# Gathering more ids between two passes of a graph network kernel, and loading the first kept rows earlier

## The chip, the cores and the metric

One core of a Trainium2 chip runs the whole program. The metric is the device time of one launch in microseconds (us). The median of the runs shown is compared, and the profile describes one further execution.

## What is computed

The input is a table `x` of 100000 nodes with 64 channels and a list of 25000 edges (`src`, `dst`, sorted by `dst`). Four graph layers follow one another, and each ends with `x = layernorm(x + layer(x))`. Cut to the two layers that matter here:

```python
# layer 0: messages over the edges, summed per dst node
z = concat([x[dst], x[src], edge_attr])
msg = sigmoid(z @ W_f + b_f) * softplus(z @ W_s + b_s)
x = layernorm(x + relu(x + segment_sum(msg, dst)))
# layer 1: attention over the edges, softmax per row = src
xp = (x @ W.T).reshape(n, 8, 8)
e = leaky_relu(src_score[row] + dst_score[col])
ex = exp(e - segment_max(e, row)[row])
out = segment_sum(xp[col] * (ex / segment_sum(ex, row)[row]), row)
x = layernorm(x + out)
```

Layers 2 (a graph convolution) and 3 (min, max, mean and deviation per node, then a gated update) work on every node and on the same edges.

## The kernel before

Edges are worked in chunks of 512 (`CH`), three chunks to a round (`W`, the index `g`), 17 rounds (`ROUNDS`). 25000 edges fill 49 chunks, so rounds 0 to 15 have three real chunks and round 16 has one. A chunk's rows are fetched or written by four indirect DMAs of 128 rows each, all of them issued by GpSimd (POOL in the profile). POOL issues a gather or a scatter in about 1 us, and it runs its program in the written order.

The stages up to the change's end, in order of time:

1. **Sort and lists.** VectorE sorts the edges by `dst` and by `src`, and eight lists of indices (`idx`) come out. Semaphore `s_idx` at 8 says that all are there.
2. **The pass `la`**, 17 rounds: the messages of layer 0, edge by edge in the given order, written to a table `M` (`mm_sem`). POOL gathers both ends of each edge for it (`edge_ends`). In the same rounds VectorE and ScalarE also compute the node rows that no edge touches (`d1_centre` and what follows it) and SyncE (SP) writes them to the table `T` (`dense1_out`, `s_d1o`).
3. **The pass `l0`**, 17 rounds: POOL gathers the messages in the order of `dst` (`messages`, line 915, tile `eca`), the engines sum them with a masked scan and normalise, POOL scatters the new rows to `T` (`rows_new`, line 926, tile `ot`). For round i the order on POOL is `messages(i + 1)`, then `rows_new(i)`. `messages(0)` waits for all of `M` (line 953), and what follows it for `s_d1o` (line 956).
4. **The pass `l1`**, 17 rounds: POOL gathers for each edge, in the order of `src`, the row of its own node and the row of its `dst` node from `T` (`gathers1`, line 964, tile `gat`). The second gather needs the `dst` id of each edge in that order, and these ids (`dli`, the first half of the tile `idxo`) are themselves gathered by four indirect DMAs a chunk (`dst_rows`, line 935). Tile `gat` has one buffer for each chunk of a round, so `gathers1(i)` waits until ScalarE has packed the chunk of round i - 1 (`pack`) and VectorE has copied its flag (lines 970 and 971). A round's result goes to a table `H1` by SP (`l1_out`, line 729, `h1_sem`).
5. **The kept rows.** Some rows of `H1` (the last edge of each run) belong in `T`. SP loads a chunk of `H1` into one of six places in `eca` (`kept_rows_in`, line 718, `KB` is 6), POOL scatters it to `T` (`kept_rows_out`, line 979, four DMAs a chunk, 49 chunks), and only after the last one has landed does the pass over all nodes (layers 2 and 3) begin.

The order on POOL around the change, lines 949 to 954 and 985 to 993:

```python
            pool.wait_ge(s_idx, 8)
            for i in range(DFIRST):
                dst_rows(i)
            for g in G:
                pool.wait_ge(mm_sem[g], 16 * ROUNDS)
            messages(0)
...
            for i in range(ROUNDS):
                gathers1(i)
                if DFIRST <= i + 1 < ROUNDS:
                    dst_rows(i + 1)
            for g in G:
                pool.wait_ge(L1.gat[g], 128 * rounds_of(g))
            for c in EDGE_CHUNKS:
                kept_rows_out(c)
```

`DFIRST` is 5: the ids of rounds 0 to 4 are gathered ahead of the pass `l0` (60 DMAs), the ids of round 5 and later in the pass `l1`, each one round ahead (136 DMAs: twelve for each of the rounds 5 to 15, four for round 16).

On SP the pass `l1` is a loop of `l1(i)`: load the mask of round i + 1 once VectorE is past its last scan of round i (`l1_in`, line 724), then write the rows of round i. After round 15 (line 744) it waits until all of these writes have landed, loads chunks 0 to 5 of the kept rows, writes the rows of round 16 (`l1_out(ROUNDS - 1)`, line 748) and then loads chunks 6 to 48, each as soon as its place in `eca` has been scattered.

In the rounds of `l1` VectorE runs six scans of 64x512 for the segment maximum and six for the sums. The scan at line 1391 of chunk 0 (written to `sc`, the first scan of a round) marks the round below.

Of the kernel before, what the change touches and what calls it, by code (L numbers as in the profile page):

```python
# [53 lines left out]
ROUNDS = -(-E // (W * CH))  # L54
# [3 lines left out]
EW = 2 * C + 5  # L58
SETS = 6
FIRST = 2 * W  # L60
DFIRST = 5
NTV = -(-E // P)
SF = 256
SN = P * SF
# [84 lines left out]
def gnn_kernel(nc, x, src, dst, ea128, ea4, node_vec, Wf, bf, Ws, bs, W1, a_src, a_dst, W2, b2,  # L149
               W3, We, be, Wpre, bpre, Wpost, bpost, Wih, bih, Whh, bhh,  # L150
               k_mats, k_idx, k_sign, out, T, X3, H1, H3, EC, KD, MK, CN):
    with ExitStack() as ctx:
# [190 lines left out]
        def par_sems(name, width=W):  # L343

            return [sem(f"{name}{g}") for g in range(width)]
# [48 lines left out]
        h1_sem = par_sems("s_l1_h1")  # L394
# [195 lines left out]
        def over_rounds(eng, body, last=ROUNDS, peel=1):  # L590

            for i in range(peel):
                body(i)
            with eng.Fori(peel, last) as i:
                body(i)

        @block.sync
        def _(sp):
# [7 lines left out]
            def after(steps, i, name, g=0):  # L606
                hold(steps.sem, steps.at(i, name, g))
# [81 lines left out]
            def rows_of(table, i, g):  # L689
                return table[bass.ds((W * i + g) * P, P), :].rearrange("p (t k) -> p t k", t=4)  # L690
# [24 lines left out]
            def rows_at(table, c):  # L715
                return table[bass.ds(c * P, P), :].rearrange("p (t k) -> p t k", t=4)

            def kept_rows_in(c):
                b = c % KB
                if c >= KB:  # L720
                    sp.wait_ge(kept_out[b], 64 * (c // KB))
                sp.dma_start(kept[b], rows_at(H1, c)).then_inc(kept_in[b], 16)

            def l1_in(i):
                for g in G:
                    after(L1.dve, i - 1, "num", g)
                    load_mask(L1, g, 1, i)

            def l1_out(i):
                for g in G:  # L730
                    after(L1.act, i, "out", g)
                    after(L1.dve, i, "flag", g)
                    sp.dma_start(rows_of(H1, i, g), ot[:, g, :, :]).then_inc(h1_sem[g], 16)

            def l1(i):
                l1_in(i + 1)
                l1_out(i)
            l1_in(0)
            for h in range(2):
                sp.wait_ge(s_eat_act, h + 1)  # L740
                sp.dma_start(EAT[:, h * HT * P:(h + 1) * HT * P].rearrange("k (j q) -> j k q", q=P),
                             sc[3][0:HT, h, :].rearrange("j (k q) -> j k q", k=4)).then_inc(s_eat, 16)
            over_rounds(sp, l1, ROUNDS - 1)
            for g in G:
                sp.wait_ge(h1_sem[g], 16 * (ROUNDS - 1))
            for c in EDGE_CHUNKS[:KB]:
                kept_rows_in(c)
            l1_out(ROUNDS - 1)
            for c in EDGE_CHUNKS[KB:]:
                if c == W * (ROUNDS - 1):  # L750
# [111 lines left out]
        def _(pool):  # L862
# [24 lines left out]
            def gather_all(dest, table, index, done):  # L887
                pool.indirect_dma_start(out=dest, out_offset=None, in_=table,  # L888
                                        in_offset=bass.IndirectOffsetOnAxis(ap=index, axis=0)).then_inc(done, 16)
# [45 lines left out]
            def dst_rows(i):  # L935
                for g in G:
                    c = W * i + g
                    if not real(i, g):
                        continue
                    for t in range(4):  # L940
                        gather_all(dli[:, 4 * c + t:4 * c + t + 1], dst_r, idx[:, I_PERMS, 4 * c + t:4 * c + t + 1],
                                   s_dl_first if i < DFIRST else dl_sem[g])

# [5 lines left out]
# [3 lines that stand above are left out]
# [12 lines left out]
            def gathers1(i):  # L964
                for g in G:
                    c = W * i + g
                    if not real(i, g):
                        continue
                    if i:
                        pool.wait_ge(L1.act.sem, L1.act.at(i - 1, "pack", g))  # L970
                        pool.wait_ge(L1.dve.sem, L1.dve.at(i - 1, "flag", g))
                    for t in range(4):
                        gather_all(gat[:, g, t, 0:TW], T, idx[:, I_SRCC, 4 * c + t:4 * c + t + 1], L1.gat[g])
                    if i >= DFIRST:
                        pool.wait_ge(dl_sem[g], 64 * (i + 1 - DFIRST))
                    for t in range(4):
                        gather_all(gat[:, g, t, TW:2 * TW], T, dli[:, 4 * c + t:4 * c + t + 1].bitcast(U32), L1.gat[g])
# [6 lines left out]

            pool.wait_ge(s_dl_first, 64 * W * DFIRST)
# [4 lines that stand above are left out]
# [1583 lines left out]
```

## Time and profile before

| | us |
|---|---|
| median of 3 runs | 4809.06 |
| lowest, highest | 4806.28, 4811.72 |
| the profiled execution | 4795.22 |
| its span (first to last instruction) | 4793.4 |
| PE busy in the span | 2651.1 (55%) |
| DVE busy | 2586.3 (54%) |
| ACT busy | 2274.6 (47%) |
| POOL busy | 2673.8 (56%) |

No engine is busy for much more than half of the span, because the stages follow one another and lean on different engines. The busy time of POOL leaves out the 0.30 us that lie between two of its DMAs ("issue"), so a POOL at 77% in a stretch can be a POOL that never waits. Positions in time below are us from the start of the span.

### The profile page before, as it was taken

What the parts mean: (1) busy time and instruction counts of PE and PEld (TensorE: products, weight loads), DVE (VectorE), ACT (ScalarE), POOL (GpSimd) and SP (SyncE); (2) the same over time, 40 slices, a digit from 0 to 9 for tenths busy, and PEclk for the clock granted to TensorE, in tenths of its full rate; (3) what the DMA queues carried; (4) which work ended last, traced back from release to release, by engine and by line L of the source; (5) the groups of instructions that cost most, each with busy time, mean ns of one, the idle gap of its engine ahead of it and who ended that gap; (6) DMA issues with size and microseconds to landing.
All of it is one profiled execution on the core that took longest, in us unless ns stands there. A gap on an engine that the chain in (4) does not pass through costs nothing.

```text
span 4793.4 us, 43631 instructions
## 1 busy us (share of the span) xinstructions
PE 2651.1 (55%) x7624; PEld 1210.8 (25%) x7624; DVE 2586.3 (54%) x3979; ACT 2274.6 (47%) x4060; POOL 2673.8 (56%) x2573
## 2 busy tenths in 40 slices
PE   0344444544422222200787777887877876877776
PEld 0222231211111111100333333333333332323222
DVE  7677774333276555600565655566655643654554
ACT  0245552222233222300677777776777763655554
POOL 7778846777667777677321222212222207777775
PEclk9866665555555555555899999999999986988887
DMA  4344432222121112122122122222221213333331
GB/s 68 86 150 176 169 146 82 63 63 64 43 54 43 49 35 49 42 56 53 54 60 63 52 66 56 59 63 57 60 65 51 63 40 105 112 103 92 98 98 57
DMA packets 335414, 355.60 MB, mean 74 GB/s; under 512 B 204883, under 2 KB 221848, under 8 KB 335190
## 3 DMA queue, kind: packets, MB, share of 16 engines
q1 hardware_dynamic: 234946, 275.77, 18.7%
q0 software_dynamic: 81536, 78.21, 7.1%
q10 hardware_dynamic: 18836, 0.60, 0.3%
q8 instruction: 28, 0.46, 0.0%
q14 instruction: 68, 0.56, 0.0%
HBM read 254.59 MB, written 107.03 MB: 75 GB/s over the span
## 4 chain that ended last, share of the span: by engine, by line
PE 31%; POOL 21%; issue 17%; DVE 16%; ACT 10%; DMA 3%; ACTq 1%; DVEq 1%; SPq 0%; POOLq 0%
PE ps L1716 24%; POOL T L897 5%; POOL out L897 3%; POOL gat L888 3%; POOL d1x L888 3%; POOL d1x L892 3%; ACT ksign L2088 3%; POOL eca L888 3%; DVE sc L1071 3%; PE ps L1734 3%; DVE ksign L1059 2%; PE ps L1966 2%; DVE d1s L1086 1%; DVE d1o L1068 1%; DVE d1s L1115 1%
## 5 line engine op out<-in xcount | busy, mean ns | idle before, releaser
L888 POOL DMA_INDIRECT gat<-T,idx x588 | 591.3, 1006 | 1254.8 <-PE ps L1916 1056.6
L1716 PE MATMUL ps<-ksign,mats 128*128 128x512 f32 (+1 forms) x636 | 417.9, 756 | 141.9 <-DVE ksign L1068 99.0
L1740 PE MATMUL ps<-mats,ksign 64*128 64x64 f32 (+1 forms) x540 | 85.9, 305 | 736.9 <-DVE ksign L1059 736.9
L1059 DVE TENSOR_TENSOR ksign<-ps,ksign 128x512 f32<-128x512 f32 (+1 forms) x208 | 141.9, 688 | 605.1 <-ACT ksign L2088 604.0
L2088 ACT ACTIVATE ksign<-ps 128x512 f32<-128x512 f32 (+1 forms) x301 | 179.6, 597 | 519.6 <-PE ps L1716 279.2
L888 POOL DMA_INDIRECT sc<-in_x,idxo x288 | 325.7, 1131 | 88.8 <-issue 85.3
L1734 PE MATMUL ps<-mats,pk 128*128 128x128 f32 x536 | 118.6, 383 | 440.3 <-DVE pk L1059 241.5
L888 POOL DMA_INDIRECT d1x<-X,idx x196 | 206.4, 1053 | 182.7 <-DMA d1x<-H 123.2
L1740 PEld LDWEIGHTS ps<-mats,ksign 64*128 64x128 f32 (+1 forms) x540 | 63.4, 185 | 822.2 <-issue 618.2
L888 POOL DMA_INDIRECT eca<-M,idx x196 | 188.8, 963 | 126.0 <-issue 66.4
L897 POOL DMA_INDIRECT out<-ot,idx x196 | 206.8, 1055 | 87.0 <-issue 58.2
L888 POOL DMA_INDIRECT idxo<-in_dst,idx x196 | 219.6, 1120 | 59.7 <-issue 59.4
L1716 PE MATMUL ps<-ksign,dg 128*128 128x512 f32 x428 | 220.6, 597 | 52.8 <-DVE ksign L1059 52.8
L897 POOL DMA_INDIRECT T<-ot,idx x196 | 205.2, 1047 | 73.2 <-issue 53.9
L892 POOL DMA_INDIRECT d1x<-X,idx x196 | 209.9, 1071 | 59.8 <-issue 59.8
L897 POOL DMA_INDIRECT T<-eca,idx x196 | 193.1, 985 | 87.2 <-issue 58.2
L888 POOL DMA_INDIRECT gat<-T,idxo x196 | 195.6, 998 | 59.7 <-issue 59.1
L1716 PE MATMUL ps<-sf,mats 128*128 128x512 f32 (+1 forms) x368 | 225.9, 700 | 3.6 <-DVE sf L1068 0.4
L1059 DVE TENSOR_TENSOR ksign<-ksign 128x512 f32<-128x512 f32 (+1 forms) x185 | 125.0, 690 | 175.3 <-ACT ksign L2088 174.8
L1716 PEld LDWEIGHTS ps<-ksign,mats 128*128 128x128 f32 (+1 forms) x636 | 114.5, 207 | 385.8 <-issue 354.1
L1734 PEld LDWEIGHTS ps<-mats,pk 128*128 128x128 f32 x536 | 88.6, 197 | 462.9 <-issue 460.8
L1716 PE MATMUL ps<-lists,dg 128*128 128x512 f32 x400 | 204.2, 592 | 0.0
(454 smaller groups left out, 7439.2 us busy)
## 6 DMA issues: line engine op xcount, KB each, us to landing
mk<-MK SPq DMA_DIRECT2D x152, 256.0 KB, 3.5
T<-d1o SPq DMA_DIRECT2D x32, 805.7 KB
dn<-T SPq DMA_DIRECT2D x100, 257.8 KB
d1x<-in_x SPq DMA_DIRECT2D x32, 781.2 KB
out<-sc SPq DMA_DIRECT2D x100, 250.0 KB
M<-dn SPq DMA_DIRECT2D x51, 266.0 KB, 10.3
sc<-EAT SPq DMA_DIRECT2D x25, 512.0 KB
d1r<-RW SPq DMA_DIRECT2D x25, 512.0 KB, 3.8
```

The lines of the kernel that those rows point to most:

```text
L888: pool.indirect_dma_start(out=dest, out_offset=None, in_=table, in_offset=bass.IndirectOffsetOnAxis(ap=index, axis=0)).then_inc(done, 16)
L892: pool.indirect_dma_start(out=dest, out_offset=None, in_=table, in_offset=bass.IndirectOffsetOnAxis(ap=index, axis=0), bounds_check=bound, ...
L897: pool.indirect_dma_start(out=table, out_offset=bass.IndirectOffsetOnAxis(ap=index, axis=0), in_=source, in_offset=None, bounds_check=node ...
L1059: dve.tensor_tensor(out_, a, b, op).then_inc(done, 1)
L1068: dve.scalar_tensor_tensor(out=out_, in0=a, scalar=s, in1=b, op0=op0, op1=op1).then_inc(done, 1)
L1071: dve.tensor_tensor_scan(out=out_, data0=d0, data1=d1, initial=initial, op0=op0, op1=op1).then_inc(done, 1)
L1086: dve.reduce_sum(d1_sums(0, h), d1o_h[h], AX_X).then_inc(d1_dve.done("sum"), 1)
L1716: m = pe.matmul(dest, lhsT, rhs, start=(k == 0), stop=(k == len(parts) - 1))
L1734: m = pe.transpose(dest[:, blk[t]], a, ident)
L1740: m = pe.transpose(dest[:, rows * t:rows * (t + 1)], a[0:rows, blk[t]], ident[0:rows, 0:rows])
L1966: return pe.matmul(dest, lhsT, rhs, start=first, stop=final)
L2088: act.activation(*args, **kw).then_inc(name_done, 1)
```

## The change

`DFIRST` goes from 5 to 9: the ids of rounds 0 to 8 are gathered ahead of the pass `l0`. And SP no longer loads the kept rows of chunks 0 to 5 after round 15 of `l1` but after round 13 (`KEPT_AT` is 14), then runs rounds 14 and 15, and then goes on as before. POOL's order of scatters is unchanged.

```diff
-DFIRST = 5
+DFIRST = 9
+KEPT_AT = ROUNDS - 3
...
-            over_rounds(sp, l1, ROUNDS - 1)
+            over_rounds(sp, l1, KEPT_AT)
             for g in G:
-                sp.wait_ge(h1_sem[g], 16 * (ROUNDS - 1))
+                sp.wait_ge(h1_sem[g], 16 * KEPT_AT)
             for c in EDGE_CHUNKS[:KB]:
                 kept_rows_in(c)
+            for i in range(KEPT_AT, ROUNDS - 1):
+                l1(i)
             l1_out(ROUNDS - 1)
             for c in EDGE_CHUNKS[KB:]:
```

## Rows read from the trace of the kernel before

**Rows 1.** The page: the chain that ended last, by engine.

```profile
PE 31%; POOL 21%; issue 17%; DVE 16%; ACT 10%; DMA 3%; ACTq 1%; DVEq 1%; SPq 0%; POOLq 0%
```

**Rows 2.** Windows: length, busy us of PE, PEld, DVE, ACT, POOL, granted clock, DMA.

```profile
1382.00:1419.00 37.00, 10.36 (x37) 5.52 (x36) 26.84 (x43) 13.68 (x30) 24.87 (x25) 0.58 0.20 54
1739.00:1787.00 48.00, 11.78 (x37) 5.39 (x36) 27.15 (x44) 13.79 (x30) 36.99 (x37) 0.57 0.17 42
```

**Rows 3.** Groups of POOL in `l1`, 1269 to 1986.5: busy, mean ns, idle before.

```profile
L888 POOL DMA_INDIRECT gat<-T,idx x196 | 201.0, 1025 | 79.1 <-issue 55.5 <-ACT pk L2088 19.2 <-DMA T<-ot,idx 4.1
...
L888 POOL DMA_INDIRECT idxo<-in_dst,idx x136 | 143.5, 1055 | 41.4 <-issue 41.1 <-DVE ot L1382 0.3
```

**Rows 4.** Chain in order of time: first scan of rounds 1, 4, 6 and 15.

```profile
1344.51 1.28 DVE sc L1071
...
1455.94 1.28 DVE sc L1071
...
1547.95 1.28 DVE sc L1071
...
1978.05 1.28 DVE sc L1071
```

**Rows 5.** Id gathers ahead of `l0`: group, min/median/max ns; landing of all L888 gathers.

```profile
L888 POOL DMA_INDIRECT idxo<-in_dst,idx x60 | 76.1, 1268 | 18.3 <-issue 18.3
...
L888 POOL DMA_INDIRECT idxo<-in_dst,idx x60: 941/946/2380, 578.5 to 671.6; - x60
...
DMA to landing us min/median/max: 2.2/2.5/7.7
```

**Rows 6.** Timeline of POOL from the last of them to the first scatter of `l0`.

```profile
671.57 0.94 POOL L888 DMA_INDIRECT idxo<-in_dst,idx  x1 [0.30 <-issue]
732.16 2.18 POOL L888 DMA_INDIRECT eca<-M,idx  x1 [59.64 <-DMA M<-dn]
...
748.40 0.94 POOL L888 DMA_INDIRECT eca<-M,idx  x1 [0.30 <-issue]
756.58 0.94 POOL L888 DMA_INDIRECT eca<-M,idx  x1 [7.24 <-issue]
...
777.23 1.00 POOL L897 DMA_INDIRECT T<-ot,idx  x1 [5.85 <-ACT ot L2088]
```

**Rows 7.** Chain in order of time, last rounds of `la`: node rows' second sum.

```profile
606.35 3.46 DVE d1s L1115 x2
...
669.20 3.47 DVE d1s L1115 x2
...
733.52 3.46 DVE d1s L1115 x2
```

**Rows 8.** Timeline of DVE, first round of `l0`: flag of chunk 2, then scans.

```profile
754.56 0.17 DVE L1352 COPY ea4d<-eca 128x16 f32<-128x16 f32 x1 [3.86 <-DMA eca<-M,idx]
...
756.53 4.08 DVE L1071 TENSOR_TENSOR_SCAN sc<-mk,sc,ps 64x512 f32<-64x512 f32 x3 [1.73 <-DMA mk<-MK]
```

**Rows 9.** Waits of POOL, 756 to 1270 (`l0`): total, times, longest.

```profile
POOL T L897 <- ACT ot L2088: 14.3, 3, 7.0
```

**Rows 10.** Timeline of POOL, end of `l1` and the kept rows.

```profile
1984.69 1.37 POOL L888 DMA_INDIRECT gat<-T,idxo  x1 [0.30 <-issue]
2012.98 1.00 POOL L897 DMA_INDIRECT T<-eca,idx  x1 [26.91 <-DMA eca<-H]
...
2047.03 0.97 POOL L897 DMA_INDIRECT T<-eca,idx  x1 [1.17 <-DMA eca<-H]
```

**Rows 11.** Timeline of SP's queue in the same stretch.

```profile
2009.43 4.00 SPq L722 DMA_DIRECT2D eca<-H  x6
2042.23 1.51 SPq L733 DMA_DIRECT2D H<-ot  x3
2043.79 4.91 SPq L722 DMA_DIRECT2D eca<-H  x6
```

**Rows 12.** Groups of POOL, 2046.5 to 2267 (kept rows from chunk 6).

```profile
L897 POOL DMA_INDIRECT T<-eca,idx x172 | 167.3, 972 | 53.3 <-issue 51.2 <-DMA eca<-H 1.2 <-DMA T<-eca,idx 0.9
```

## The prediction

> **What bounds the kernel now.** The chain that ended last is shared out over all engines [rows 1], so a share of the whole says little, and I read it by stage. In `l1` two kinds of rounds stand side by side [rows 2]. In a 37 us window of the early rounds POOL is busy for 24.9 us with 25 DMAs, which with 0.30 us of issue each is 32.4 us: it has 4 to 5 us to spare. In a 48 us window of the late rounds it runs 37 DMAs in 37.0 + 11.1 = 48.1 us: no spare time at all, while VectorE, ScalarE and PE do the same work as before (27, 14 and 12 us). The groups of POOL say the same: in all of `l1` it waits 19.2 us for ScalarE's pack, and issues otherwise [rows 3]. The difference between the two kinds is the twelve id gathers of a round, which rounds 0 to 4 don't need.
>
> The marks of the rounds give the two periods [rows 4]. From round 1 to round 4 there are three rounds in 111.43 us, 37.14 each: the chain through ScalarE, PE and VectorE. From round 6 to round 15 there are nine in 430.10 us, 47.79 each: POOL. Everything before `l1` and after it isn't touched in its own work, so what counts there is when it starts.
>
> **Part 1, the id gathers removed from `l1`.** Rounds 5 to 8 lose their 12 id gathers, 48 in all. By POOL's own price in `l1` (1.055 busy + 0.30 issue = 1.36 us [rows 3]) that is 65 us less work on POOL, but the time can't fall by this much, as the other chain takes over at 37.14. The pattern that in the kernel before starts at round 4 (the first id gathers behind `gathers1(4)`) now starts at round 8. So rounds 8 to 15 after stand to each other like rounds 4 to 11 before; four rounds at 47.79 fall out and four at 37.14 come in. Gain: 4 x (47.79 - 37.14) = **42.6 us**. What covers the rest of the 65 us is the chain of the other engines; late next in rounds 5 to 8 is ScalarE's pack, for which POOL will wait as it does in rounds 1 to 4. The wait ahead of `l1` for the early ids and the per-chunk waits keep their form and are long met, at no cost.
>
> **Part 2, the same 48 gathers ahead of `l0`.** POOL ends its 60th at 672.5 and then stands still for 59.64 us, until the last write of `M` [rows 6]. The room is not quite enough. The price in this stretch is (76.1 + 18.3) / 60 = 1.573 us [rows 5], dearer than in `l1`, because the wide VectorE instructions of this pass hold some of the gathers (median 0.946, longest 2.38 us [rows 5]). 48 x 1.573 = 75.5, so they end near 748.3 instead of 672.8, and `messages(0)` starts 16.2 us later than 732.16. VectorE goes on with the same node rows until 741, so I take this price and not the bare 0.94 + 0.30 = 1.24, which would give 59.5 us, an end at 732.3 and no delay; these are the two ends.
>
> How much of the 16.2 us passes on? Queued behind the gathers are `messages(0)`, then the wait for the node rows (`s_d1o`, met at 756.3 [rows 6]), then `messages(1)`, then the scatters of round 0. `messages(0)` needs 12 x 1.25 = 15 us without VectorE beside it and ends at 763.3; its last rows land about 2.5 us later, the median landing of the gathers [rows 5] (in the kernel before, beside the writes of the node rows, it was 5.2 us from 749.34 to the flag of chunk 2 at 754.56 [rows 6, 8]). That puts the flag of chunk 2 at 765.8 to 768.5 instead of 754.56. Before, the three scans started at 756.53, set by the mask's load, and took 4.08 us, so the scan of chunk 2 began at 759.2 [rows 8]. After, it begins 1.4 us behind its flag (transposes), at 767.2 to 769.9: 8.0 us later, or 10.7. I take 8.0, since those writes have landed by then. The rest of round 0 and the first scatter [rows 6] go with it: 777.23 becomes 785.2. `messages(1)` ends by 779 and is hidden in front of that. From there POOL has hardly a wait in `l0`: 14.3 us in three pieces, 5.85 of them this first one [rows 6, 9]. So nothing takes the delay back, and `l1` starts **8.0 us** later. Ends: 0 and 16.2.
>
> Do the gathers slow the pass `la` beside them? Two of its rounds with the id gathers beside them took 669.20 - 606.35 = 62.85 us, two without them 733.52 - 669.20 = 64.32 [rows 7]. So no; what is left as a bound is 2 us for the two rounds.
>
> On the other side there is a rule that speaks against the change. The Trainium skill's page "SBUF — State Buffer", section "🔬 SBUF: two separate sides", says that a VectorE operation of certain kinds locks GpSimd out of a shared port, so that it cannot write the descriptors of its DMAs meanwhile, and gives about 620 ns alone against about 3100 ns overlapped for one DMA. By its 3100 ns for every one of the 48 the sum would be 149 us in place of 75.5, an estimate from that page, and the change would lose. The longest of 60 gathers here took 2.38 us and the median 0.946, so this case's trace agrees that some are held, and not that all are.
>
> **Part 3, the kept rows of chunks 0 to 5 loaded earlier.** POOL's last gather of `l1` ends at 1986.1, then it waits 26.91 us for the first kept rows, which SP issues only at 2009.43 [rows 10, 11]. After, they are in `eca` long before, and the 24 scatters start right behind the last gathers. But chunk 6 is loaded behind `l1_out(16)` in SP's order, before and after. That write is issued at 2042.23, the load at 2043.79, and POOL goes on at 2047.03 after 1.17 us of waiting: by then the 24 scatters were just done [rows 10, 11]. So the 26.91 us of idle POOL move from ahead of the 24 scatters to behind them, and chunk 6 starts as before, 5 us behind the end of round 16. **Gain 0** (ends: 0, and the 26.91 + 1.17 = 28.1 us of waiting, the latter only if chunk 6 were free to load). The 172 scatters from chunk 6 on run without a gap (53.3 us idle, 51.2 of them issue [rows 12]) and keep their length. The wait that is added on SP, for the writes of round 13, has `l1(14)` queued behind it: the mask of round 15, which is not issued before VectorE's last scan of round 14 anyway, more than a write's landing later. The six loads take 4.0 us of SP's queue [rows 11], in the same hole. Cost 0.
>
> **Sum.** -42.6 + 8.0 + 0 = -34.6 us. The profiled execution took 4795.22 (span 4793.4), which gives 4760.6 (span 4758.8). The median is 13.84 above it, and the difference carries over: 4809.06 - 34.6 = **4774.5**.
>
> **Rivals.**
> - *The delay passes on in full.* If landing or contention at the start of `l0` eats what the mask covered, all 16.2 us go through: -26.4, or 4782.7. For it: `messages(1)` and the scatters stand in one queue behind `messages(0)`. Against: chunk 2's rows lay 4.7 us in wait for its scan (754.56 to 759.2), and the writes that slowed their landing are over. Chance 0.10.
> - *No delay.* The held gathers fall together with what VectorE does anyway, or the first scatters catch up: -42.6, or 4766.5. Against: 20 gathers for each round of `la` is what the 60 show. Chance 0.08.
> - *The kept rows pay too.* If chunk 6 could be loaded without round 16, 28.1 us more: 4746.4. Against is the written order on SP. Chance 0.03.
> - *Slower: the id gathers starve beside the pass `la`.* The place is 672.8 to 741, the mechanism that each gather waits for a wide VectorE instruction to end. At the longest price seen, 2.38 + 0.30 = 2.68 us, 48 take 128.6 us and end at 801.4, 53 us behind my end; the delay of `l1` is 61 us and the sum +18.5, or 4827.6. It decides from 2.29 us a gather (an end at 782.9, a delay of 42.6). Against: the mean of 60 in the same surroundings is 1.573. This is the rule of the skill's page driven to its end. Chance 0.03.
> - *The four rounds don't quicken*, because something in the middle of `l1` other than the ids sets 47.79. Then only the delay is left: +8.0, or 4817.1. Against: in the late rounds POOL's issues fill the period to 0.3 us. Chance 0.03.
>
> **How the numbers follow.** My forecast has 0.73, the rivals 0.27. A measurement of this kernel tells about 0.2% (9.6 us) from no change. All cases with a gain beyond it: 0.94; the one within it is the last rival, 0.03; slower by more, 0.03. The range: below, no delay (4766.5) less the 1.17 us of wait on chunk 6 and the scatter of the runs (2.7, from the median to the highest), 4762.6, rounded to 4762; above, the full delay (4782.7) with the 2 us of `la` and the same 2.7, 4787.
>
> **What would show it.** In the changed profile: 108 id gathers ahead of `l0`, ending near 748; the idle time of 59.64 us gone and `messages(0)` starting there; the first scatter of `l0` near 785; the marks of the rounds of `l1` 37.1 us apart up to round 8 and 47.8 from round 10; 24 scatters straight behind the last gather of `l1`, and then about 25 us of waiting for `H1` rows in front of chunk 6. I am wrong if the gathers' mean ahead of `l0` is far from 1.57, if the rounds 5 to 8 are not at 37, or if chunk 6 comes sooner than 5 us behind the write of round 16.

## The result and the profile after

| us | before | after |
|---|---|---|
| median (4 runs each) | 4810.39 | 4772.2 |
| lowest, highest | 4806.28, 4816.55 | 4755.63, 4775.52 |
| span of the profiled execution | 4793.4 | 4753.8 |

The ratio is 0.9913, with a 95% interval of 0.9893 to 0.9933: 38.2 us by the medians, where 34.6 were forecast. The profiled execution of after is the fastest of its four runs, 39.6 us shorter in span than that of before. Where these 39.6 us lie is read stage by stage.

**Ahead of layer 0.** The group of POOL's id gathers from 577 to 752, then the timeline of POOL around their end (start, length, engine, line; in brackets the idle time before and what ended it):

```profile
L891 POOL DMA_INDIRECT idxo<-in_dst,idx x108 | 135.8, 1257 | 32.9 <-issue 32.6 <-DMA M<-dn 0.3
```

```profile
733.29 2.37 POOL L891 DMA_INDIRECT idxo<-in_dst,idx  x1 [0.30 <-DMA M<-dn]
...
747.23 0.94 POOL L891 DMA_INDIRECT idxo<-in_dst,idx  x1 [0.30 <-issue]
748.48 0.94 POOL L891 DMA_INDIRECT eca<-M,idx  x1 [0.30 <-issue]
...
777.81 0.94 POOL L891 DMA_INDIRECT eca<-M,idx  x1 [0.30 <-issue]
785.88 1.00 POOL L900 DMA_INDIRECT T<-ot,idx  x1 [7.13 <-ACT ot L2091]
```

There are 108 gathers at (135.8 + 32.9) / 108 = 1.562 us, and the 59.64 us of waiting for `M` [rows 6] are gone: `M` was complete while the gather at 733.29 stood next, and `messages(0)` starts only at 748.48, 16.3 us later than before. Of these 16.3 the first scatter of `l0` keeps 785.88 - 777.23 = 8.65. The timeline of VectorE shows how:

```profile
765.02 0.19 DVE L1355 COPY ea4d<-eca 128x16 f32<-128x16 f32 x1 [4.71 <-DMA eca<-M,idx]
765.12 0.16 DVE L1356 CAST idx<-eca 128x4 uint32<-128x4 f32 x1
765.19 4.07 DVE L1074 TENSOR_TENSOR_SCAN sc<-mk,sc,ps 64x512 f32<-64x512 f32 x3
```

All three scans now start behind the flag of chunk 2 (765.02), as VectorE's program has the three flags in front of them; before, they started with the mask at 756.53 [rows 8]. The difference is 8.66.

**Layer 1.** The chain in order of time, first scan of rounds 1, 4, 8, 9, 10 and 15, and two windows (length; busy us of PE, PEld, DVE, ACT, POOL; granted clock; DMA), one of an early and one of a late round:

```profile
1354.07 1.28 DVE sc L1074
...
1467.07 1.28 DVE sc L1074
...
1617.27 1.28 DVE sc L1074
...
1661.59 1.28 DVE sc L1074
...
1709.59 1.28 DVE sc L1074
...
1948.53 1.28 DVE sc L1074
```

```profile
1504.60:1542.20 37.60, 11.33 (x38) 5.67 (x36) 27.03 (x44) 13.79 (x30) 25.46 (x25) 0.59 0.21 53
1852.70:1900.70 48.00, 11.70 (x37) 5.38 (x36) 27.21 (x44) 13.78 (x30) 37.19 (x36) 0.57 0.28 59
```

Rounds 4 to 8 are (1617.27 - 1467.07) / 4 = 37.55 us apart, rounds 10 to 15 (1948.53 - 1709.59) / 5 = 47.79, to the digit the late period of before [rows 4]. The groups of POOL in the pass, against [rows 3]:

```profile
L891 POOL DMA_INDIRECT gat<-T,idx x196 | 205.3, 1047 | 98.5 <-issue 55.5 <-ACT pk L2091 33.3 <-DVE ot L1385 5.4
...
L891 POOL DMA_INDIRECT idxo<-in_dst,idx x88 | 92.6, 1052 | 26.8 <-issue 26.5 <-DVE ot L1385 0.3
```

48 of the 136 id gathers are gone, and POOL's waits for the pack and the flags grow from 19.2 to 38.7 us: the part of the removed work that the other chain takes over.

**The kept rows.** Timeline of POOL, last gather of `l1`, then scatters 1, 24 and 25; and SP's queue (the last two lines from a view that starts at 2000):

```profile
1955.17 1.39 POOL L891 DMA_INDIRECT gat<-T,idxo  x1 [0.30 <-issue]
1958.93 1.14 POOL L900 DMA_INDIRECT T<-eca,idx  x1 [2.37 <-DMA gat<-T,idxo]
...
1991.01 0.97 POOL L900 DMA_INDIRECT T<-eca,idx  x1 [0.30 <-issue]
2017.16 0.97 POOL L900 DMA_INDIRECT T<-eca,idx  x1 [25.18 <-DMA eca<-H]
```

```profile
1884.31 4.00 SPq L723 DMA_DIRECT2D eca<-H  x6
...
2012.72 1.53 SPq L734 DMA_DIRECT2D H<-ot  x3
2014.30 193.31 SPq L723 DMA_DIRECT2D eca<-H  x43
```

The six loads are issued at 1884.31 and the scatters follow the gathers with 2.37 us of waiting, but 25.18 us of it now stand ahead of chunk 6, whose load is issued behind the write of round 16 as before [rows 10, 11]. Chunk 6 starts 68.63 us behind the first scan of round 15; in the kernel before it was 2047.03 - 1978.05 = 68.98.

**The account.** Round 15 comes 29.5 us earlier, chunk 6 29.9, and the pass over all nodes 30.0 (its first load moves from 2267.67 to 2237.65). That pass, up to layer 3, is then 2.8 us shorter, and layer 3, from the first gather of its rows to its last scatter, takes 821.6 in place of 828.4: 6.8 more. Neither has a changed instruction, so 9.6 of the 39.6 us lie where nothing was changed. The two windows of layer 3, before and then after:

```profile
3955.60:4784.00 828.40, 612.70 (x1650) 242.18 (x1650) 422.27 (x550) 429.09 (x627) 622.13 (x587) 0.83 0.32 96
```

```profile
3922.80:4744.40 821.60, 614.11 (x1650) 242.88 (x1650) 422.36 (x550) 429.05 (x627) 621.15 (x587) 0.83 0.33 97
```

### The profile page after: what moved, and what is told of

The parts are those of the page before. It is cut to its first block, busy times and chain, and to the rows that moved or that the text cites. A ratio compares the mean times of both kernels' runs of the same rounds, so it can differ in the third digit from the quotient of the medians.

```text
span 4753.8 us, 43585 instructions
## 1 busy us (share of the span) xinstructions
PE 2651.6 (56%) x7624; PEld 1213.0 (26%) x7624; DVE 2588.5 (54%) x3979; ACT 2274.2 (48%) x4060; POOL 2687.1 (57%) x2573
## 4 chain that ended last, share of the span: by engine, by line
PE 31%; POOL 21%; DVE 17%; issue 16%; ACT 10%; DMA 4%; ACTq 1%; DVEq 1%; SPq 0%; POOLq 0%
PE ps L1719 25%; POOL T L900 5%; POOL eca L891 3%; POOL out L900 3%; POOL d1x L891 3%; POOL d1x L895 3%; DVE sc L1074 3%; PE ps L1737 3%; ACT ksign L2091 3%; POOL gat L891 2%; DVE ksign L1062 2%; PE ps L1969 2%; DMA T<-d1o 1%; DVE d1s L1118 1%; DVE d1s L1089 1%
## 5 line engine op out<-in xcount | busy, mean ns | idle before, releaser
L900 POOL DMA_INDIRECT T<-ot,idx x196 | 205.9, 1050 | 74.4 <-issue 54.2
## 6 DMA issues: line engine op xcount, KB each, us to landing
T<-d1o SPq DMA_DIRECT2D x32, 805.7 KB
```

The source lines that it names most:

```text
L900: pool.indirect_dma_start(out=table, out_offset=bass.IndirectOffsetOnAxis(ap=index, axis=0), in_=source, in_offset=None, bounds_check=node ...
```

## The experiments

The theory: each round whose ids are gathered early is worth the difference between POOL's period and the other chain's in `l1`; it costs what the gathers run over the free stretch ahead of `l0`; and the earlier loads of the kept rows are worth nothing, because chunk 6 stays behind round 16. The rivals: the kept rows pay a part; the gain beyond 34.6 us is the change's own; early ids always pay.

### The kept rows' part alone and left out

Ids only:

```diff
-KEPT_AT = ROUNDS - 3
+KEPT_AT = ROUNDS - 1
```

> The ids of nine rounds ahead of layer 0, kept rows loaded as before the change. My theory (part 3 is worth nothing, since chunk 6 stays behind the write of round 16 on SP): the same time as the changed kernel within 5 us, that is 36 to 40 us under the kernel before; chunk 6 is scattered from about 2017, after a wait of 1 to 2 us, and the wait of 26 us stands ahead of chunk 0 again. Rival (the kept rows pay a part of what came beyond my 34.6 us): 5 to 10 us slower than the changed kernel, with chunk 6 later than 2020.

Measured against the kernel before: 0.9929 (0.9915 to 0.9943), 29.7 us by the medians (4760.92 and 4790.58). Chunk 6 starts at 2022.48 behind 1.39 us of waiting, and 28.65 us stand ahead of chunk 0. From the first scan of round 15 (1953.90) to chunk 6 it is 68.58 us, against 68.63 in the changed kernel: the kept rows' part moves nothing. But two of the forecasts missed: the gain is 29.7 us and not 36 to 40, and chunk 6 is later than 2020, both as the rival had it. The place has another reason: this kernel's whole profile sits some 6 us later from the start of `l1` on. Already its pass `la`, with the same instructions, ends later: SP issues its last writes of messages from 738.30 on, against 729.04 in the changed kernel. Its layer 3 takes 838.5 us, and the execution that was profiled was the slowest of its six. The median is 8.5 us nearer to the kernel before than the changed kernel's was in another set of runs, so the times alone did not decide. It was run again below, beside the changed kernel.

Kept rows only:

```diff
-DFIRST = 9
+DFIRST = 5
```

> Only the six kept loads moved, DFIRST back at 5. My theory: 0 +- 3 us against the kernel before; POOL scatters chunk 0 right behind its last gather at 1986 and waits about 25 us ahead of chunk 6, which starts at 2047 +- 2. Rival (the kept rows pay): 5 us or more faster, chunk 6 well ahead of 2045.

Measured: 0.9999 (0.9990 to 1.0008), no change. POOL's timeline, scatters 1, 24 and 25:

```profile
1994.44 1.01 POOL L900 DMA_INDIRECT T<-eca,idx  x1 [2.30 <-DMA gat<-T,idxo]
...
2025.03 0.97 POOL L900 DMA_INDIRECT T<-eca,idx  x1 [0.30 <-issue]
2053.95 0.97 POOL L900 DMA_INDIRECT T<-eca,idx  x1 [27.94 <-DMA eca<-H]
```

The wait has moved from ahead of the first scatter to ahead of the 25th. The place was forecast at 2047; this execution had round 0 of `l1` 4.7 us later and round 15 7.7 us later than the first profile of before, and chunk 6 stands 2053.95 - 1985.80 = 68.15 us behind round 15, as in the others.

### Chunks 6 to 11 loaded ahead of round 16's write

```diff
             for i in range(KEPT_AT, ROUNDS - 1):
                 l1(i)
+            for c in EDGE_CHUNKS[KB:2 * KB]:
+                kept_rows_in(c)
             l1_out(ROUNDS - 1)
-            for c in EDGE_CHUNKS[KB:]:
+            for c in EDGE_CHUNKS[2 * KB:]:
```

> As the changed kernel, but SP also loads kept chunks 6 to 11 ahead of the write of round 16. My theory (the written order on SP makes part 3 worth nothing): the wait of 25.2 us ahead of chunk 6 goes, POOL scatters 48 times without a gap from 1959 to about 2022, chunk 12 follows with no wait, and the kernel is 25 +- 3 us faster than the changed one, 61 to 66 under the kernel before. Rival (the node pass is held by the end of round 16 or by something else, not by POOL's scatters): under 10 us of gain, with a new wait behind chunk 11 or ahead of the node pass.

Measured: 0.9869 (0.9854 to 0.9884), 59.6 us under the kernel before (61 to 66 were forecast). SP's queue and POOL's timeline, scatters 1, 24, 25 and 49:

```profile
1976.01 16.04 SPq L723 DMA_DIRECT2D eca<-H  x6
2011.11 1.54 SPq L734 DMA_DIRECT2D H<-ot  x3
2012.69 11.51 SPq L723 DMA_DIRECT2D eca<-H  x6
```

```profile
1957.49 1.00 POOL L902 DMA_INDIRECT T<-eca,idx  x1 [2.63 <-DMA gat<-T,idxo]
...
1989.29 0.97 POOL L902 DMA_INDIRECT T<-eca,idx  x1 [0.30 <-issue]
1990.56 1.32 POOL L902 DMA_INDIRECT T<-eca,idx  x1 [0.30 <-issue]
...
2022.73 0.97 POOL L902 DMA_INDIRECT T<-eca,idx  x1 [0.30 <-issue]
```

Chunk 12 starts at 2022.73, where the changed kernel has it at 2047.80: 25.1 us. So what made part 3 worthless was the written order on SP, and nothing deeper: six loads on the other side of one write free 25 us.

### Eight rounds and twelve

```diff
-DFIRST = 9
+DFIRST = 8
```

> DFIRST at 8 instead of 9, kept rows as in the changed kernel. My theory (the delay of layer 0 is what the id gathers run over): 96 id gathers end near 729 at 1.57 us each, before the last write of M at 732, so the first scatter of layer 0 is back at 777 +- 1 in place of 785.9; three rounds of layer 1 at 37.5 in place of 47.8 gain 31 us and no delay is paid: 30 to 32 us under the kernel before, 0 to 3 us from the nine rounds. Rival (the delay has another cause, such as the landing queue): the first scatter stays later than 780 and the gain is 22 to 24 us.

Measured: 0.9932 (0.9918 to 0.9946), 31.5 us. The gathers end at 729, `messages(0)` starts at 733.62 behind 4.76 us of waiting for `M`, and the first scatter is at 778.17: 0.9 us later than in the kernel before, where `messages(0)` started 1.5 us later with this execution's last write of `M`; the id gathers themselves delay nothing. The ninth round brings its gain in `l1` (about 10 us, the difference of the two periods) and pays 7.7 us of it back at `l0` (785.88 - 778.17).

```diff
-DFIRST = 9
+DFIRST = 12
```

> DFIRST at 12, kept rows as in the changed kernel. My theory (beyond the free stretch each further id gather delays layer 0 by its full price, about 1.25 us without VectorE beside it): 36 more gathers end near 793, the first scatter of layer 0 comes 45 us later than in the changed kernel, near 831; layer 1 gets three more rounds at 37.5 in place of 47.8, 31 us less. Net 12 to 16 us slower than the changed kernel. Rival (ids gathered early always pay, as layer 0 takes the delay back): as fast as the changed kernel or faster.

Measured: 0.9964 (0.9951 to 0.9978), 15.1 us under the kernel before and 25 slower than the changed kernel on the same chip (4785.23 and 4760.14): the direction as forecast, but outside the 12 to 16 that the theory gave. Layer 1 did what it should (round 0 to 15 in 600.1 us in place of 631.6), yet the first scatter of `l0` came at 835.80, 49.9 us later and not 45. The reason stands in the timeline of POOL:

```profile
752.86 0.95 POOL L891 DMA_INDIRECT idxo<-in_dst,idx  x1 [0.30 <-issue]
759.96 0.94 POOL L891 DMA_INDIRECT idxo<-in_dst,idx  x1 [6.15 <-issue]
```

Between two id gathers with no wait in the program POOL did nothing for 6.15 us. Without it the delay would be about the 45 us of the forecast. Layer 3 took 828.2 us here against 821.6 in the changed kernel beside it, which is the rest.

### The remaining ids spread over the rounds

The 88 id gathers left in `l1` go out one chunk behind each of the rounds 0 to 8 and two behind the later ones, instead of three chunks behind each round from 8 on:

```diff
+ONE_EACH = 9
...
-                if DFIRST <= i + 1 < ROUNDS:
-                    dst_rows(i + 1)
+                for _ in range(1 if i < ONE_EACH else 2):
+                    if todo:
+                        later[todo[0] % W] += 1
+                        dst_chunk(todo.pop(0))
+                assert not todo or todo[0] >= W * (i + 2)
```

Here `todo` is the list of the chunks from round 9 on, `dst_chunk` issues the four DMAs of one, and a round waits for all that were issued before it (`64 * later[g]`).

> The changed kernel, but the 88 id gathers that are left in layer 1 are spread over its rounds: one chunk (4 DMAs) behind the gathers of rounds 0 to 8, two chunks behind those of rounds 9 to 15. My theory (POOL idles 4 to 5 us a round at 37.5 us, and the chain of the other engines takes over there): rounds at 38 +- 1 us up to round 9 and 42.6 after it (32 DMAs at 1.33); from the first scan of round 0 to that of round 15 it takes 597 us in place of 631.6, and the kernel is 28 to 38 us faster than the changed one. Rival (ids of one chunk behind each round hold up the next gathers, whose buffer is single, so the early rounds pay it in full at 5.3 us): the early rounds go to 42 and the gain is under 10 us.

Measured: 0.9841 (0.9827 to 0.9854), 34.6 us faster than the changed kernel beside it (4725.54 and 4760.14). The chain, first scan of rounds 0, 6, 9 and 15:

```profile
1319.62 1.28 DVE sc L1083
...
1546.33 1.28 DVE sc L1083
...
1659.02 1.28 DVE sc L1083
...
1917.01 1.34 DVE sc L1083
```

Rounds 0 to 9 take 37.7 us each and rounds 9 to 15 43.0, 597.4 us in all where 597 were forecast. In its group of row gathers POOL no longer waits for any pack: the spare time of the early rounds is used up. It was not quite enough: rounds 0 to 8 took 301.9 us, against 297.5 in the changed kernel beside it, half a microsecond a round.

With both this edit and the one for chunks 6 to 11:

> The spread ids and kept chunks 6 to 11 loaded ahead of the write of round 16, in one kernel. My theory: the two add up, 34 + 25 = 59 +- 6 us faster than the changed kernel, 90 to 100 under the kernel before. Rival (they share a wait): under 45 us.

Measured: 0.9811 (0.9798 to 0.9824), 49.5 us faster than the changed kernel (4710.67 and 4760.14) and 89.7 under the kernel before. Forecast were 59 +- 6, and under 45 by the rival: neither holds. Up to the kept rows the two add up in full: chunk 12 starts at 1987.30, where the changed kernel's repeated profile has it at 2046.61, 59.3 us. Behind that some 10 us are given back: the pass over all nodes took 1691.2 us in this profile against 1683.6, and layer 3 3.3 us more. Over the profiles the length of that pass goes roughly with TensorE's granted clock in its first 100 us: 1683.6 to 1683.8 us at 0.83, 1684.8 to 1687.9 at 0.80 to 0.81, 1689.9 at 0.78 (ids only) and 1691.2 at the 0.76 of this profile. Why the clock was lower here is open; one profile can't tell a cause from chance. The kernel is still the fastest of all that were run.

### The changed kernel again, and four on one chip

> The changed kernel once more, on the chip of these runs. My theory: what its first profile gained beyond my 34.6 us lies in layer 3, whose length from the first gather of its rows to the last scatter was 821.6 us there, 828.4 in the kernel before, 838.5 and 838.0 in the first two experiments, all with the same instructions. So this profile repeats the marks up to the kept rows (first scatter of layer 0 near 785.9, round 0 to 15 in 631.6, chunk 6 behind a wait of 25) within 2 us from layer 0 on, while layer 3 may again differ by up to 17; against the kernel before 32 to 38 us. Rival (the change itself shortens layer 3): again about 7 us shorter than in the kernel before.

Measured: 0.9915 (0.9901 to 0.9928), 40.2 us, just beyond the 32 to 38 of the forecast. First scatter of `l0` at 784.82, round 15 at 1947.90 and chunk 6 at 2015.96, within 2 us of the first profile (785.88, 1948.53, 2017.16). Round 0 to 15 took 630.5 us, and the wait ahead of chunk 6 was 27.90 us, 2.9 more than forecast. Layer 3 again took 821.6 us, so on this run alone the rival stood.

> The changed kernel as it is, beside the next three on one chip, so that they can be told apart. Against the kernel before, 30 to 40 us; the kernels' earlier medians came from different chips (38.2 and 40.2 us under the kernel before for this one, 29.7 without the kept rows' part, 31.5 with eight rounds of ids).

> Ids of nine rounds ahead, kept rows as before the change. My theory (the kept rows' part is worth nothing): within 3 us of the changed kernel on this chip. Rival (that part pays once the ids are moved): 6 to 10 us slower than the changed kernel, as the medians of two chips side by side would have it.

> DFIRST at 8. My theory (the ninth round gains its 10.2 us in layer 1 and pays 8 of them back ahead of layer 0): 0 to 3 us slower than the changed kernel. Rival (the ninth round's delay is taken back somewhere): 6 to 10 us slower.

> Kept chunks 6 to 11 loaded ahead of the write of round 16. My theory: 25 +- 3 us faster than the changed kernel on this chip. Rival (a part of it is given back later, in the node pass or in layer 3, as the medians of two chips, 19 us apart, would have it): 17 to 21 us.

| one chip, 5 rounds | median | against before | ratio (95%) | layer 3 in its profile |
|---|---|---|---|---|
| before | 4800.16 | | | |
| changed | 4763.60 | -36.6 | 0.9922 (0.9909 to 0.9935) | 828.6 |
| ids only | 4765.35 | -34.8 | 0.9925 (0.9910 to 0.9940) | 831.4 |
| eight rounds | 4768.37 | -31.8 | 0.9930 (0.9917 to 0.9943) | 821.6 |
| kept twelve | 4739.33 | -60.8 | 0.9873 (0.9858 to 0.9888) | 821.6 |

The kept rows' part is worth 1.75 us here, inside the intervals, and chunk 6 starts at 2017.86 with it and at 2017.28 without. Eight rounds are 4.8 us behind nine, between what theory and rival gave (0 to 3, and 6 to 10), and the intervals of the two overlap. Twelve kept chunks give 24.3. Of the 8.5 us that lay between the first medians of the changed kernel and of ids only, each against the kernel before in its own set of runs, 1.75 are left side by side.

The column on the right bears on the rest: the changed kernel itself has a layer 3 of 828.6 us, the length of the kernel before, while two other kernels with the same instructions have 821.6. Over all fourteen profiles it lies anywhere from 821.6 to 838.5. The 6.8 us in the first pair of profiles is therefore no gain of the change.

## Why the prediction was right

Its sum was -42.6 + 8.0 + 0 = -34.6, and the point of the pass over all nodes, the last that the change can reach, moved by 30.0 in the first pair of profiles.

- **Part 1, the rounds.** The mechanism was right: the early period reaches to round 8, the late one is 47.79 as before. The size was off. I priced the early period at 37.14, the mean of three rounds of before [rows 4]; it was 37.55 in the new rounds, and the rounds 0 to 4 that I had left alone took 150.11 us in place of 147.62. That is 1.6 + 2.5 us. Only the first of the two belongs to the change: in the two other profiles of the changed kernel the new rounds took 37.46 and 37.51 us each, but the rounds 0 to 4 took 147.61 and 148.04, as before. The step that was mis-sized is the price of the early period, as the mean of the first rounds is not what later ones take. Those grow: in the changed kernel's second profile the rounds from 2 on take 37.00, 37.21, 37.36, 37.45, 37.50 and 37.54 us, and with twelve early rounds they settle at 37.5 to 37.6 up to round 11. It is so in each of the other profiles with the ids in the old order, the changed kernel's first alone excepted. What grows with them are TensorE's products for the scores. Timeline of PE in that second profile, rounds 1, 3, 5 and 7, the first product and, from round 5 on, the second:

```profile
1348.72 1.19 PE L1719 MATMUL ps<-z,w_score 128*64 128x512 f32 x2
...
1422.96 1.62 PE L1719 MATMUL ps<-z,w_score 128*64 128x512 f32 x2
...
1497.12 1.97 PE L1719 MATMUL ps<-z,w_score 128*64 128x512 f32 x2
1498.88 1.17 PE L1719 MATMUL ps<-si,w_score 128*64 128x512 f32 x2
...
1571.93 1.97 PE L1719 MATMUL ps<-z,w_score 128*64 128x512 f32 x2
1573.69 1.32 PE L1719 MATMUL ps<-si,w_score 128*64 128x512 f32 x2
```

  In the first profile after the change they are long from the first rounds on, in that of before they still grow. The same trio in an early round after, and then in one of before:

```profile
1499.20 1.97 PE L1719 MATMUL ps<-z,w_score 128*64 128x512 f32 x2
1500.96 1.36 PE L1719 MATMUL ps<-si,w_score 128*64 128x512 f32 x2
1502.16 1.02 PE L1719 MATMUL ps<-z,w_score 128*64 128x512 f32 x2
```

```profile
1413.90 1.61 PE L1716 MATMUL ps<-z,w_score 128*64 128x512 f32 x2
1415.34 1.02 PE L1716 MATMUL ps<-si,w_score 128*64 128x512 f32 x2
1416.20 1.02 PE L1716 MATMUL ps<-z,w_score 128*64 128x512 f32 x2
```

  The granted clock is 0.50 in the 3 us ahead of either trio (the lower level, 1.2 GHz) and rises within it, later in that of after (0.77 over the 3.5 us from 1500) than in that of before (0.86 over the 3.5 us from 1414). In the second profile of the changed kernel it is 0.96 over the first 3.5 us of round 1's trio and 0.66 over those of round 7's. PE has been idle for 24 to 26 us ahead of each round's work in both kernels. Why the rise comes later from round to round, and why it came late at once in one profile, stays open.
- **Part 2, the delay.** 8.0 forecast, 8.65 measured. The price of a gather (1.573 against 1.562), the end of the gathers (748.3 against 748.2) and the start of `messages(0)` held. What I had not seen is that the three scans wait together behind the flag of chunk 2; I let only the third wait for it, 1.4 us for transposes behind that flag, which no row gives, and in the trace the scans begin 0.17 us behind it. That the two readings lie 0.7 us apart is luck. So is some of the rest: the first scatter is at 784.82 and 786.68 in the two other profiles of the changed kernel and at 779.49 in the other one with five rounds ahead (kept rows only), so the delay is anything from 5.3 to 9.5 us by the pair that is taken. The 48 gathers took 74.4 us, from 673.78 to 748.17, with single ones held up to 2.38 us. The Trainium skill's page "SBUF — State Buffer", section "🔬 SBUF: two separate sides", gives about 3100 ns for a DMA issued by GpSimd that a VectorE copy holds up on the shared port; by that figure for all 48 an estimate would be 149 us. The trace agrees with the lock for some: the gather at 733.29 took 2.37 us and ended 0.8 us behind a TENSOR_TENSOR of VectorE (733.02 to 734.84), but the two at 735.97 and 737.22 took 0.94 us each within its TENSOR_REDUCE of 734.76 to 738.30. The rows set the price.
- **Part 3, the kept rows.** 0 forecast, 0.4 us by the marks (from round 15 to chunk 6 it takes 68.1 to 69.0 us in all the profiles that keep the write of round 16 in front, so 0.4 is no gain), 1.75 by the medians of one chip. The 25 us ahead of chunk 6 are where they were said to be. Chunk 6 came 4.44 us behind the issue of round 16's write (2012.72 to 2017.16), where I had called anything sooner than 5 a sign of being wrong; in the kernel before it was 4.80, and I had rounded that up.
- **The total.** By the marks the change is worth about 30 us in the first pair of profiles, 4.6 less than the sum; the other 9.6 of the 39.6 us between the two spans come from stages with no changed instruction, and the medians' 38.2 can't be divided in this way. But one pair is a poor ruler. The pass over all nodes starts at 2237.65, 2236.64 and 2238.52 in the three profiles of the changed kernel, and at 2267.67 and 2274.80 in the two with five rounds ahead: 29 to 38 us, with 34.6 inside. In the sets with the changed kernel the medians gave 38.2, 40.2 and 36.6. So the total fits as well as can be read here, and that it hides a mis-sized first term is partly luck.

The rivals: the delay in full, none, and the starved gathers are ruled out by the first scatter at 785.88 and by 1.562 us a gather. The rounds did quicken. The kept rows pay only once SP's order is changed too.

## What to carry to other kernels

Work that is moved off a bound engine pays only down to the next chain's period, and costs from the point at which the free stretch is full: here eight rounds fit, and the ninth gave back most of its gain. A period is better taken from rounds that no longer change than from the mean of the first few. Before moving a whole block ahead, see whether the rounds have spare time of their own, as one chunk of ids a round cost the early rounds half a microsecond each and, with two chunks in each later one, gave 34.6 us more. And when a load is issued earlier so that a wait goes, look at what its queue issues next: the wait had only moved from the first scatter to the 25th until six more loads passed the one write that stood between.

## What the runs showed of the hardware that I had not expected

- Layer 3, with the same 587 or so POOL DMAs in every kernel, takes 821.6 to 838.5 us from one profile to the next. In part its length goes with the time for which POOL is busy in it: 821.6 with 621.2 busy (changed), 828.6 with 628.2 (changed, beside its neighbours), 838.5 with 637.9 (ids only). But the time in which it is not busy differs too, 200.2 to 207.5 us over the fourteen profiles: 821.6 also came with 616.7 busy (changed, again). So the same DMAs are busy for longer or shorter, and wait for longer or shorter; what decides it is open.
- POOL can stand still with no wait in its program: 6.15 us between two id gathers with twelve early rounds, 8 us behind the issue of the two writes of node rows (805.7 KB each) and three masks, at 740.05 to 745.36. In the eight profiles with nine early rounds in which POOL issues gathers at that moment, one idle time there is 0.54 to 0.97 us in place of 0.30, and ends 14.3 to 15.7 us behind the issue of the first of these writes; with twelve rounds it begins 13.8 us behind it. Why it was once 6 us long is open. The 7.24 us of the kernel before at nearly the same place [rows 6], marked "issue" as well, are another thing, the wait for the node rows as I had read it: they stand ahead of the first gather behind this wait, and where these writes are issued 10.6 us later (ids only, 749.91 in place of 739.33), the idle time ahead of that gather ends 10.9 us later too (767.52 in place of 756.58). In the changed kernel POOL comes to this gather at 763.75 and has no idle time.
- The medians of the kernel before were 4810.4, 4790.6, 4800.4 and 4800.2 us in four sets of runs. A few us between two kernels were only readable where both ran side by side, and the two medians of the changed kernel on one chip still differ by 3.5 us (4760.14 and 4763.60).
